# Placing one-hots in two pairs, and two matmul steps moved behind the last router step

**Profiler page.** One profiled execution on the slowest core, in us unless ns is written; L12 is line 12 of the kernel. 1 busy time (PEld: TensorE's weight loads), 2 busy tenths in 40 slices (PEclk: granted clock), 3 DMA queues, 4 the chain that ended last, 5 costly groups with the idle time before them and its releaser, 6 DMA issues.

```text
span 849.7 us, 14678 instructions
## 1 busy us (share of the span) xinstructions
PE 829.0 (98%) x4466; PEld 703.9 (83%) x4466; DVE 551.2 (65%) x849; ACT 391.3 (46%) x624; POOL 509.3 (60%) x516
## 2 busy tenths in 40 slices
PE   8999999999999999999999999999999999999995
PEld 7888888889878888888887788888888888888884
DVE  6686867685757888998769775444555444555431
ACT  6333433343223444443652345556555556555552
POOL 2377787877158678774521435666656666656644
PEclk9999999999999999999999999999999999999998
DMA  8534343344019998850211496899988899999866
GB/s 288 201 121 135 114 150 125 131 135 147 26 38 277 296 326 265 250 163 21 91 48 28 152 338 152 208 206 193 193 211 215 200 210 193 190 206 220 204 117 87
DMA packets 70569, 145.90 MB, mean 172 GB/s; under 512 B 11776, under 2 KB 23552, under 8 KB 70528
## 3 DMA queue, kind: packets, MB, share of 16 engines
q1 hardware_dynamic: 53504, 104.90, 38.1%
q0 software_dynamic: 17024, 40.48, 25.9%
HBM read 100.37 MB, written 44.99 MB: 171 GB/s over the span
## 4 chain that ended last, share of the span: by engine, by line
PE 69%; DMA 9%; DVE 8%; issue 5%; POOL 5%; SPq 3%; ACT 1%; POOLq 0%; DVEq 0%; ACTq 0%
PE PS L226 17%; PE PS L228 17%; PE PS L227 17%; PE PS L239 9%; PE PS L1811 4%; DMA stat_d<-mean_var 3%; DMA Tz<-stat_d 3%; DVE QY L1204 2%; POOL prod L392 2%; DMA prod_hl_d<-prod 1%; POOL QY L392 1%; DMA dsk<-in_dskip 1%; SPq L278 1%; PE PS L744 1%; POOL xn L409 1%
## 5 line engine op out<-in xcount | busy, mean ns | idle before, releaser
L226 PE MATMUL PS<-QY_rounded,wh 128*128 128x512 f32 (+1 forms) x376 | 153.1, 407 | 0.0
L228 PE MATMUL PS<-QY_rounded,wl 128*128 128x512 f32 (+1 forms) x376 | 145.7, 387 | 0.0
L1526 POOL DMA_INDIRECT out_y<-QY,idy x72 | 114.5, 1590 | 44.5 <-ACT QY L1620 33.2
L227 PE MATMUL PS<-QY_rounded,wh 128*128 128x512 f32 (+1 forms) x312 | 120.0, 385 | 0.0
L2082 DVE TENSOR_TENSOR hTl<-hh,hTh 128x512 fp32r<-128x512 f32 (+1 forms) x39 | 27.5, 704 | 107.6 <-ACT hTh L1601 107.6
L1503 POOL DMA_INDIRECT xg<-xs_d,idx x64 | 77.2, 1206 | 28.8 <-POOL idx L1499 13.7
L228 PEld LDWEIGHTS PS<-QY_rounded,wl 128*128 128x128 f32 x376 | 70.6, 188 | 15.1
L226 PEld LDWEIGHTS PS<-QY_rounded,wh 128*128 128x128 f32 x376 | 71.0, 189 | 11.0
L1090 POOL TENSOR_TENSOR term<-Y,Q 128x768 f32<-128x768 f32 x32 | 59.7, 1865 | 31.2 <-PE PS L239 9.7
L1620 ACT ACTIVATE QY<-PS,WPOS 128x512 f32<-128x512 f32 x76 | 52.4, 690 | 55.0 <-PE PS L228 55.0
L2064 DVE TENSOR_TENSOR wl<-ws,wh 128x1024 fp32r<-128x1024 f32 x57 | 69.8, 1225 | 9.6 <-ACT wh L1609 9.5
(11 more groups left out here) (255 smaller groups left out, 2117.7 us busy)
## 6 DMA issues: line engine op xcount, KB each, us to landing
ws<-in_gu_w SPq DMA_DIRECT2D x38, 512.0 KB, 5.3
prod_hl_d<-QY SPq DMA_DIRECT2D x18, 576.0 KB, 3.6
ws<-in_dn_w SPq DMA_DIRECT2D x19, 512.0 KB, 6.5
C<-in_ctx SPq DMA_DIRECT2D x32, 256.0 KB, 5.6
odd_high<-prod_hl_d SPq DMA_DIRECT2D x12, 576.0 KB, 5.9
odd_low<-prod_hl_d SPq DMA_DIRECT2D x12, 576.0 KB, 5.9
Tz<-kpad_d SPq DMA_DIRECT2D x20, 256.0 KB, 5.5
xs_d<-xn SPq DMA_DIRECT2D x16, 256.0 KB, 2.2
```

What stands on the lines that cost most here:

```text
L226: pe.matmul(out_, lh, rh, start=first, stop=False)
L227: pe.matmul(out_, lh, rl, start=False, stop=False)
L228: return pe.matmul(out_, ll, rh, start=False, stop=last)
L1526: nc.gpsimd.indirect_dma_start(out=out, out_offset=bass.IndirectOffsetOnAxis(ap=idy[:, t:t + 1], axis=0), in_=yo[:, t], in_offset=None, co ...
```

**Timings so far.**

| what | value |
|---|---|
| median of 3 runs | 855.72 us |
| profiled execution, its own time | 851.62 us |
| its span | 849.7 us |
| PE busy | 829.0 us (98%) |
| DVE, ACT, POOL busy | 551.2, 391.3, 509.3 us |
| granted TensorE clock, mean | 0.997 |
| one shared step (six matmuls, from 437.44 to 438.82) | 1.38 us |
| router loop's last matmul starts | 435.84 us |
| 64 placing matmuls (L1778) | 458.69 to 477.2 us |
| placing weight load (L1778), min/median/max | 111/116/132 ns |
| one tile's three one-hot instructions on DVE (463.02 to 463.95) | 0.92 us |

**Task.**

```python
logits = x @ gate_weight.T                       # 2048 tokens, 16 experts
biased = sigmoid(logits) + expert_bias           # best 2 of 4 groups are kept
_, sel = top_k(masked, 4)                        # 4 experts for each token
w = take(scores, sel); w = w / w.sum() * 2.5
out = sum over e of w_e * (silu(x @ g_e.T) * (x @ u_e.T) @ d_e.T)
shared = silu(x @ shared_gate.T) * (x @ shared_up.T) @ shared_down.T
return x + out + shared
```

**Patch.** The one-hots of a tile were laid out as [column, choice] with the four choices of a column side by side (8 bytes from one column to the next for one choice). They are now [pair, column, 2]: 4 bytes from one column to the next. The column numbers that VectorE compares with are held twice instead of four times, with a small fourfold copy for the expert one-hots. `shared_step(1, 0, 1)` and `(1, 0, 2)` no longer stand in the router loop's steps 10 and 11 but, with `(1, 0, 3)`, behind the last router step.

```diff
@@ -84,11 +84,11 @@
         X = sb("X", [P, NT, D])
         ident = sb("ident", [P, P])
 
-        Tz, Tzr, Tzh = zip(*[sb_halves(f"Tz{k}", [P, D], [P, 2, P, TOPK]) for k in range(2)])
-        C2, C2r, C2h = zip(*[sb_halves(f"C2{k}", [P, DC * B, 2 * CD], [P, 2, NCOL, TOPK]) for k in range(2)])
+        Tz, Tzr, Tzh = zip(*[sb_halves(f"Tz{k}", [P, D], [P, 2, 2, P, TOPK // 2]) for k in range(2)])
+        C2, C2r, C2h = zip(*[sb_halves(f"C2{k}", [P, DC * B, 2 * CD], [P, 2, 2, NCOL, TOPK // 2]) for k in range(2)])
         LB = DC * B
         qER, qERr = sb_twice("qER", [P, 2, DC, S])
-        with nc.sbuf_tensor("prod0_halves", [P, HOT, NCOL, TOPK], F16) as prodh:
+        with nc.sbuf_tensor("prod0_halves", [P, HOT, 2, NCOL, TOPK // 2], F16) as prodh:
             pass
         prod = [sb("prod0", [P, DC, B, NPAIR]),
                 qER[:].rearrange("p a c s -> p (a c s)")[:, 0:LB * NPAIR].rearrange("p (c b n) -> p c b n", c=DC, b=B)]
@@ -1327,8 +1327,8 @@
         V8 = sb("V8", [P, NT, 8])
         I8 = sb("I8", [P, NT, 8], U32)
         EF = sb("EF", [P, NT, TOPK], F16)
-        OH = prodh[:].rearrange("p k n r -> p (k n r)")[:, 0:NT * NE * TOPK].rearrange("p (t e r) -> p t e r", t=NT, r=TOPK)
-        OH2 = C2h[0][:].rearrange("p k n r -> p (k n r)")[:, 0:NT * NE * 2].rearrange("p (t e r) -> p t e r", t=NT, r=2)
+        OH = prodh[:].rearrange("p k a n r -> p (k a n r)")[:, 0:NT * NE * TOPK].rearrange("p (t e r) -> p t e r", t=NT, r=TOPK)
+        OH2 = C2h[0][:].rearrange("p k a n r -> p (k a n r)")[:, 0:NT * NE * 2].rearrange("p (t e r) -> p t e r", t=NT, r=2)
         OT = xn3_all[:, 0:2].rearrange("p k n -> p (k n)").rearrange("p (t r e) -> p t r e", t=NT, r=TOPK)
         SELr = sb("SEL", [P, NT + 1, NE], F32R)
         SEL = SELr[:, 0:NT].bitcast(F32)
@@ -1343,7 +1343,8 @@
         DEST = sb("DEST", [P, NT, TOPK])
         DI, LOWI, HII = (sb(n, [P, NT, TOPK], I32) for n in ("DI", "LOWI", "HII"))
         LOW, HIF = (sb(n, [P, NT, TOPK], F16) for n in ("LOW", "HIF"))
-        iota_r = sb("iota_r", [P, P, TOPK], F16)
+        iota_2 = sb("iota_2", [P, P, 2], F16)
+        iota_4 = sb("iota_4", [P, NE, TOPK], F16)
         empty = lower[:].rearrange("p e f -> p (e f)")[:, 0:NCOL]
         LAST = sb("LAST", [P, 1], I32)
         SLE = xn3[2][:, 0:NSLOT * NE].rearrange("p (s e) -> p s e", e=NE)
@@ -1668,7 +1669,8 @@
                 x3_high(act, NT - 1)
                 y_shared_out(0, 3)
                 act.wait_ge(r_in, 16 * 6)
-                act.activation(iota_r[:], free[:].unsqueeze(2).broadcast_to([P, P, TOPK]), ACT.Copy).then_inc(iota_done, 1)
+                act.activation(iota_4[:], free[:, 0:NE].unsqueeze(2).broadcast_to([P, NE, TOPK]), ACT.Copy).then_inc(iota_done, 1)
+                act.activation(iota_2[:], free[:].unsqueeze(2).broadcast_to([P, P, 2]), ACT.Copy).then_inc(iota_done, 1)
                 act.wait_ge(lg_done, 1)
                 act.activation(SC[:], LG[:], ACT.Sigmoid).then_inc(score_done, 1)
                 silu(1, 0)
@@ -1775,7 +1777,7 @@
                     pe.wait_ge(low_hot, t + 1)
                     pe.wait_ge(val_hot, t + 1)
                     for r in range(TOPK):
-                        mm = pe.matmul(PS[:, 5, 0:NCOL], lowhot[p][:, :, r], colval[p][:, :, r],
+                        mm = pe.matmul(PS[:, 5, 0:NCOL], lowhot[p][:, r // 2, :, r % 2], colval[p][:, r // 2, :, r % 2],
                                        start=(t == 0 and r == 0), stop=(t == NT - 1 and r == TOPK - 1))
                     mm.then_inc(hot_used, 1)
 
@@ -1854,7 +1856,7 @@
                 t3(EARLY + 1)
                 for d in range(DC // 2, DC):
                     shared_step(0, 0, d)
-                steps = {4: (0, 1, 0), 5: (0, 1, 1), 6: (0, 1, 2), 7: (0, 1, 3), 9: (1, 0, 0), 10: (1, 0, 1), 11: (1, 0, 2)}
+                steps = {4: (0, 1, 0), 5: (0, 1, 1), 6: (0, 1, 2), 7: (0, 1, 3), 9: (1, 0, 0)}
                 for n in range(EARLY, NT):
                     if n + 2 < NT:
                         t3(n + 2)
@@ -1869,7 +1871,8 @@
                         router(n - 1)
                 down5(0, SLOT_T - 1)
                 router(NT - 1)
-                shared_step(1, 0, 3)
+                for d in range(1, DC):
+                    shared_step(1, 0, d)
 
                 shared_gate_up(1, 1)
                 shared_gate_up(2, 0)
@@ -1986,8 +1989,8 @@
                     dve.max_index(I8[:, t], V8[:, t], MB[:, t]).then_inc(chain, 1)
                 dve.wait_ge(chain, steps[0])
                 link(dve.tensor_copy(EF[:], I8[:, :, 0:TOPK]))
-                dve.wait_ge(iota_done, 1)
-                tt(OH, EF[:].unsqueeze(2).broadcast_to([P, NT, NE, TOPK]), iota_r[:, 0:NE].unsqueeze(1).broadcast_to([P, NT, NE, TOPK]),
+                dve.wait_ge(iota_done, 2)
+                tt(OH, EF[:].unsqueeze(2).broadcast_to([P, NT, NE, TOPK]), iota_4[:].unsqueeze(1).broadcast_to([P, NT, NE, TOPK]),
                    ALU.is_equal)
                 tt(OH2, OH[:, :, :, 0:2], OH[:, :, :, 2:4], ALU.add)
                 dve.tensor_tensor(SELr[:, 0:NT], OH2[:, :, :, 0], OH2[:, :, :, 1], ALU.add).then_inc(sel_done, 1)
@@ -2018,22 +2021,27 @@
                 post(dve.tensor_copy(HIF[:], HII[:]))
                 link(dve.tensor_copy(LOW[:], LOWI[:]))
 
+                def by_pair(a, t):
+                    return a[:, t].rearrange("p (a r) -> p a r", a=2).unsqueeze(2)
+
                 def columns(t):
                     p = t % HOT
                     if t >= HOT:
                         wait_apart(dve, hot_used, t - HOT + 1)
-                    dve.tensor_tensor(colhot[p][:], iota_r[:, 0:NCOL], HIF[:, t].unsqueeze(1).broadcast_to([P, NCOL, TOPK]),
+                    dve.tensor_tensor(colhot[p][:], iota_2[:, 0:NCOL].unsqueeze(1).broadcast_to([P, 2, NCOL, 2]),
+                                      by_pair(HIF, t).broadcast_to([P, 2, NCOL, 2]),
                                       ALU.is_equal).then_inc(col_hot, 1)
 
                 def rows(t):
                     p = t % HOT
-                    dve.tensor_tensor(lowhot[p][:], iota_r[:], LOW[:, t].unsqueeze(1).broadcast_to([P, P, TOPK]),
+                    dve.tensor_tensor(lowhot[p][:], iota_2[:].unsqueeze(1).broadcast_to([P, 2, P, 2]),
+                                      by_pair(LOW, t).broadcast_to([P, 2, P, 2]),
                                       ALU.is_equal).then_inc(low_hot, 1)
 
                 def values(t):
                     p = t % HOT
                     wait_apart(dve, col_hot, t + 1)
-                    dve.tensor_scalar(colval[p][:].rearrange("p n r -> p (n r)"), colhot[p][:].rearrange("p n r -> p (n r)"),
+                    dve.tensor_scalar(colval[p][:].rearrange("p a n r -> p (a n r)"), colhot[p][:].rearrange("p a n r -> p (a n r)"),
                                       tok[:, t:t + 1], None, ALU.mult).then_inc(val_hot, 1)
 
                 def one_hots(t):
```

**Outcome.** Change in run time: +0.49%.

The changed kernel took 857.54 us (median of 22 runs, 852.54 to 862.87). The kernel before, run again beside it, took 853.27 us (22 runs, 850.44 to 857.21). The ratio is 1.0049, interval 1.0034 to 1.0063: slower by 0.49%, or 4.2 us (0.0049 x 853.27; 2.9 to 5.4).

The account below looks back on a forecast made before the run. It took TensorE as full almost without a gap, with three chains on other engines level with it and deciding. Sum: 855.7 + 1.7 (lost filling) - 0.1 (pairs) = 857.3 us; predicted 857.2, range 854.4 to 858.3.

Parts of the forecast that it names:

- the pairs: Placing matmuls with the closer one-hot stride: 6.6 us in all, perhaps halved, for a gain of 0.1 us.
- The loop's filling is lost: Router loop: 2.76 us of steps taken out, end only about 1.05 us earlier, other 1.7 us become TensorE idle time.
- The counts pin the routing chain: VectorE routing behind the router: it needs TensorE's count matmuls, which come 1.7 us later, and with them all one-hots.
- The routing chain starts 1 us earlier: VectorE behind the router loop: its routing chain was to start 1 us earlier.
- The placements get faster, and it buys nothing: Behind the counts: last placement some 2.4 us earlier, TensorE then waits about 3 us; 0.1 us of gain.
- An idle gap costs its length: Loop and placements: 1.7 us idle added to the sum, wait of about 3 us adding nothing; no clock term.
- The absolute time: Whole kernel: 857.2 us predicted, range 854.4 to 858.3.

Follow-up runs that it names:

- the pairs alone: Only the new layout of one-hots and column numbers against the kernel before, shared steps kept in the router loop; median 854.97 us, ratio 1.0025.

**Why the prediction was right in direction and too small.**

The forecast was a loss of 1.5 us (1.7 lost in the router loop and 0.1 gained by the pairs, rounded). A change within 0.2% had a chance of 0.47, and the slower kernel that came had 0.37. The kernel lost 4.2 us (2.9 to 5.4). Main cause: the change makes TensorE idle twice, for 1.25 us in the router loop and for 2.81 us behind the placements. The first costs 1.7 us of lost filling, and behind each of them the granted clock falls to half for some microseconds, which costs 1.3 us and up to 1.6 us more by the traces. Over all executions the mean clock was 0.9912 against 0.9947 before, by an estimate 3.0 us of full-speed time (0.0035 x 853 us).

- **The loop's filling is lost. Right, and the delay has the size forecast.** The forecast: with two steps (2.76 us) taken out, the loop gains only 1.05 us, as ScalarE's normalisation stands behind a table load, and 1.7 us become idle. In the trace TensorE waited for just that normalisation, and its transposes behind it came 1.04 us earlier. The wait was 1.25 us and not 1.7: before, a pass of the loop with a shared step took 3.13 us (415.65 to 418.78) and one without 1.98 (410.48 to 412.46), so two steps taken out free 2.30 us there and cost 2.76 behind the loop. With unused matmuls in this wait, behind which the clock stayed up, TensorE's matmuls that count the tokens of each expert (the counts) came 1.74 us late.
- **The counts pin the routing chain. Right.** The forecast: VectorE may start earlier, but it needs TensorE's counts, which come 1.7 us later. VectorE was through with its part of the routing earlier than it needed to be and then waited for the counts, 1.77 us in this line of the timeline of DVE after; before, the same instruction had no wait:

```profile
454.94 0.23 DVE L1942 TENSOR_TENSOR NSK<-PS,slotk 128x64 f32<-128x64 f32 x1 [1.77 <-PE PS L1884]
```

- **The routing chain starts 1 us earlier. Missed.** VectorE took up the logits 0.34 us later (its reduction stood 25.74 us behind the transposes of the loop's step 7 before, and 26.08 after). The low clock at 422 to 426 us stretched the loop's last steps. With the two steps moved, the old layout and the wait filled, the loop's last matmul did come 0.98 us earlier.
- **The placements get faster, and it buys nothing. Right.** They went from 105 to 54 ns each. The last one ended 2.05 us earlier, counted back from the matmul with which TensorE resumes behind the long wait (forecast 2.4): from 476.99 to 486.21 before, from 477.99 to 489.26 after. The copy of ScalarE that VectorE needs hangs on GpSimd, which waits for VectorE's last one-hot, not for a placement. These lines of the timelines of POOL, ACT and DVE after show the series:

```profile
477.61 1.29 POOL L1492 TENSOR_TENSOR hTl<-hh,hTh 128x512 fp32r<-128x512 f32 x1 [23.30 <-DVE prod_halves L2044]
478.86 1.29 POOL L1488 TENSOR_TENSOR hh<-hh,sg 128x512 f32<-128x512 f32 x1
```

```profile
480.19 0.63 ACT L1602 ACTIVATE hTh<-hh 128x512 fp32r<-128x512 f32 x1 [3.74 <-POOL hh L1488]
```

```profile
480.85 0.69 DVE L2118 TENSOR_TENSOR hTl<-hh,hTh 128x512 fp32r<-128x512 f32 x1 [2.02 <-ACT hTh L1602]
```

  Before, VectorE's subtraction followed right behind its index work (477.59 and 477.80); now it waits 2.02 us for ScalarE. From the counts to the end of the long wait the changed kernel is 0.16 us shorter, where the forecast had 0.1.
- **An idle gap costs its length. This is the step that failed.** The sum took the 1.7 us and the wait of about 3 us behind the placements as time at an unchanged clock, and had no term for the clock behind them. With the moved steps alone, the fall in the loop made the delay at the counts 3.05 us instead of 1.74. With the pairs alone, a part of the change that the sum had at -0.1 us, the kernel became 2.1 us slower (0.7 to 3.6); with unused matmuls in that wait it was level with the kernel before (-1.4 to 1.5 us), and its mean clock rose from 0.9930 to 0.9949. So the wait of 3 us, foreseen, did cost, though it delayed nothing itself.
- **The absolute time. Luck.** 857.54 us lies close to the 857.2 forecast only because the kernel before was at 853.27 us in the later runs and not at 855.72 as in the first three. The change in time was forecast too small by 2.7 us.

The sum as measured by the traces: 1.74 (filling) + 1.32 (clock in the loop) - 0.16 (placements) + 1.60 (clock behind the second wait) = 4.5 us, against 4.2 us by the times. It holds for this pair of profiled executions, counted from step 7 of the loop. The last term is the least certain: with only the first wait filled the times were as good as with both filled (ratios of 1.0025 and 1.0022 to the kernel before), while the pairs alone speak for it (1.0025 with the wait idle, 1.0000 with it filled).

**What to carry to other kernels.**

When the engine that sets the pace is near 98% busy, ask of each faster or moved piece not only whether the path gets shorter, but how long an idle gap it opens on TensorE: a gap that shifts nothing can still be followed by matmuls at half clock. Before work is moved out of a loop, find what else its next instruction waits for; the gap left here (1.25 us) was about as wide as ScalarE's table load (1.28 us), and the moved work had been filling it free of charge. Where a profile shows a mean clock a little under 1, look at stretches of a few microseconds around the waits, as slices of 21 us hide it, and average the clock over many executions: one alone can be short of a fall, as the profiled one before was (0.997, mean 0.9947), or have one that the change did not make.

**What the runs showed of the hardware.**

- A wait of TensorE of 1.25 us, with 0.76 us of work in the two microseconds around it, was followed by a granted clock of 0.57 over the stretch from 422 to 426 us; waits of 0.8 us behind the placements, in the kernel before and with the moved steps alone, were not followed by any. The length of a wait does not decide alone. At 86 to 90 us, far ahead of the change, TensorE waited for VectorE for 1.18 to 1.81 us in six of the eight traces, and the granted clock stayed at 1.00 behind it each time; this is the kernel before:

```profile
87.48 1.06 PE L744 MATMUL PS<-ident,xn 128*128 128x128 f32 x8 [1.39 <-DVE X L635]
```

```profile
85.00:89.00 4.00, 2.61 (x24) 2.44 (x23) 3.63 (x6) 1.31 (x3) 3.92 (x4) 1.00 0.00 0
89.00:93.00 4.00, 4.00 (x36) 4.00 (x35) 3.50 (x11) 3.01 (x6) 1.87 (x4) 1.00 0.64 240
```

  And in four of the eight traces the clock fell for about 3.5 us between 391 and 398 us with TensorE busy without a gap. What sets the one kind apart from the other is open.
- With the first wait of the changed kernel filled, one execution had the clock at 0.50 from 487 to 493 us, longer than in the others, and the stretch behind its second wait took 9.27 us instead of 8.08. The length of the fall is not the same from one execution to the next.
- Weights and moving columns of 16 bits, read 4 bytes apart in place of 8, took a placing matmul from 105 to 54 ns (128 weight columns, 124 moving columns). The layout of both operands changed at once, so which one had held it back is open.
- Two VectorE instructions on 16-bit inputs took far longer when they ran beside GpSimd: 1.81 us for the expert one-hots after, against 0.69 before, and 1.39 against 0.43 for the next but one. Timeline of DVE and of POOL after:

```profile
447.60 1.81 DVE L1942 TENSOR_TENSOR prod_halves<-EF,iota 128x1024 f16<-128x1024 f16 x1
...
449.90 1.39 DVE L1996 TENSOR_TENSOR SEL<-C_halves 128x256 fp32r<-128x256 f16 x1
```

```profile
447.57 1.29 POOL L1488 TENSOR_TENSOR hh<-hh,sg 128x512 f32<-128x512 f32 x1 [2.01 <-ACT hh L1598]
449.70 1.31 POOL L1492 TENSOR_TENSOR hTl<-hh,hTh 128x512 fp32r<-128x512 f32 x1 [0.84 <-ACT hTh L1602]
```

  Both began while GpSimd's product of two inputs was running and ended 0.55 and 0.28 us after it. The Trainium skill ("SBUF — State Buffer", section "Who interferes with whom") says that a VectorE instruction with two inputs in SBUF contends with a GpSimd instruction that reads SBUF, and calls the shared pair of ports an exclusive lock; the trace agrees. With the pairs alone, where GpSimd ran at other moments, the first of them took 0.69 us, and with the moved steps alone, in the old layout and beside GpSimd, 1.82 us, so it is not the new layout. It cost nothing here, as VectorE waited 1.77 us for TensorE's counts behind it.
